# Local attention of a recurrent model, restaged from 32 steps of a head pair to 8 tiles of 128 tokens with all heads

## Chip, cores and metric

The kernel runs on one core of a Trainium2 chip. The metric is the device time of one launch in microseconds; less is better.

## The reference, cut

Eight sequences (batches) of 1024 tokens with 128 channels pass through: a recurrent block and a gated field block (together "block 0"), a full attention over the 1024 tokens, and two layers of local attention, each followed by an MLP. The change is in the local attention alone:

```python
HEADS = 8; DIM_HEAD = 64; WINDOW = 64; QK_SCALE = 8.0
h = shift_token(x)                      # half of the channels come from the token before
q, k, v = jnp.split(h @ wqkv, 3, axis=-1)
q = l2norm(q) * qs; k = l2norm(k) * ksc # norm over the 64 channels of a head
q, k = rotary_xpos(q, k)                # q*cos*scale + rotate_half(q)*sin*scale, k with 1/scale
# token i sees the keys j with i - 64 <= j <= i
sim = jnp.einsum('bhwid,bhwjd->bhwij', bq * QK_SCALE, bk)
attn = jax.nn.softmax(jnp.where(mask, -big, sim), axis=-1)
out = jnp.einsum('bhwij,bhwjd->bhwid', attn, bv)
x = x + o @ wo                          # then shift, layer norm, w1, a * gelu(g), w2
```

## The kernel before, in words

Each engine has one program, in order, and semaphores between them. A loop runs over the batches 0 to 6, and batch 7 is written out after it. One turn of the loop has: the values of the full attention (`middle_part`, L514), local layer 0, local layer 1, and the similarities of the next batch (`similarities`, L502), which begin when that batch's sines (`trig`, written by ACT) are there and need the layers' `y_done` from their third step on. The code is float32 throughout but for the mask.

Block 0 of the next batch is worked in between. `block0` is a generator on each engine. Its PE part has 95 places, its ACT part about 99. Each `next(aside, None)` in the layers' programs issues the work of one place. Before the change a turn has 96 such places: 8 in the middle part, and in each layer 16 in the projections, 18 in the attention steps and 10 in the tail (output projection and MLP). Batch 7 has no asides, since there is no next batch. Block 0 of batch 0 runs alone at the start.

A local layer of channels-by-tokens has these stages.

- Projections, `JOBS` = 8 (4 head pairs by 2 halves of 512 tokens). PE makes q, q with its halves swapped, k and k swapped (L552, two-pass float32 matmuls of 512 columns; each call stands in the trace as two records), and one tile of v (L547). DVE multiplies each of the four by its rotary table and scale (L1243). ACT squares q and k. PE sums the squares over a head with `pair_ones` (L558) and `head_ones` (L563). ACT takes Ln and Exp of the sums. POOL adds the two parts of q and of k (L1355, L1357), and DVE scales k (L1233). The norm of q is kept in `rn_q`.
- Attention, `STEPS` = 32 (4 head pairs by 8 tiles of 128 queries with 192 keys). PE puts the mask into two score banks (L580) and adds the scores of the two heads (L583, one head in each half of the array's rows). DVE takes the row maximum (L1255, L1259). ACT makes one Exp for each head, with scale, bias and accumulated sum. DVE takes the reciprocal (L1272), POOL scales the weights (L1365), PE turns them (L598, four 128x128 transposes), ACT and DVE by turns copy them out (L1265), PE multiplies them with v (L611, one head in each half of the array's columns), DVE copies the output (L1277).
- Tail: the output projection `wo` (L627), layer norm, the MLP (L654, L660) with Gelu.

SP loads `layer_w` for each layer after the output projection of the one before, and `mlp_w` and `lvec` after `y_done`.

## Time and profile before

| | |
|---|---|
| median of 3 runs | 3751.25 us (3749.68 to 3751.38) |
| time of the profiled execution | 3754.52 us, span 3752.7 us |
| mean granted clock of TensorE | 0.926 |
| busy share PE, DVE, ACT, POOL | 84%, 55%, 49%, 23% |
| one turn of the loop | 452.5 us (644 to 1097 us in the trace) |

Busy time of PE is the time in which some matmul is in flight. The granted clock is 1.00 at 2.4 GHz and 0.50 at 1.2 GHz. A row of a timeline merges neighbouring instructions of one kind: its time runs from the first start to the last end, with the count behind the x.

### The profile page before, as it was taken

The page shows a single profiled execution, that of the slowest core. Times are in us where ns is not written, and L with a number is a line of the kernel's source. Part 1 is how long each engine was busy: PE and PEld are TensorE (multiplying, and loading weights), DVE is VectorE, ACT ScalarE, POOL GpSimd, SP SyncE. Part 2 cuts the span into 40 slices and gives each one's busy share as a digit, 9 for nine tenths or more (in the row PEclk, how much of TensorE's full clock was granted, in tenths as well). Part 3 has the DMA queues.
Part 4 walks back from the last instruction along what each step waited for, and adds up shares of the span by engine and source line. Part 5 has one row for each costly group of instructions (what it writes and reads, how often), then busy time and mean ns, then how long its engine had stood idle before and what let it go on. Part 6 is the DMA issues. An engine that isn't in the chain of part 4 may idle for free.

```text
span 3752.7 us, 48261 instructions
## 1 busy us (share of the span) xinstructions
PE 3152.2 (84%) x15856; PEld 1704.8 (45%) x15856; DVE 2072.1 (55%) x4981; ACT 1854.4 (49%) x3937; POOL 854.7 (23%) x804
## 2 busy tenths in 40 slices
PE   3588897988878899788988889888897988979897
PEld 1254453544535445444444444444454544535444
DVE  3346465565546565475654746546465565554554
ACT  2237454464535555355543655437454374543443
POOL 0013130231302223032230313213131131302231
PEclk7798998989989999889999899998998989989999
DMA  1000000100000000100001000010000100000000
GB/s 50 0 29 1 23 1 1 35 1 23 1 32 4 3 21 1 35 1 18 7 1 35 1 20 4 1 35 1 23 1 1 35 1 23 1 1 29 18 7 6
DMA packets 25402, 49.95 MB, mean 13 GB/s; under 512 B 3888, under 2 KB 20656, under 8 KB 22832
## 3 DMA queue, kind: packets, MB, share of 16 engines
q1 hardware_dynamic: 25136, 46.58, 3.7%
q8 instruction: 145, 2.38, 0.3%
q14 instruction: 121, 0.99, 0.1%
HBM read 42.38 MB, written 4.19 MB: 12 GB/s over the span
## 4 chain that ended last, share of the span: by engine, by line
PE 63%; DVE 15%; ACT 14%; issue 5%; POOL 2%; SPq 0%; ACTq 0%; DVEq 0%; DMA 0%; POOLq 0%
PE ps L552 10%; PE ps L342 7%; PE ps L502 6%; PE ps L598 5%; PE ps L611 5%; PE ps L654 4%; PE ps L583 4%; ACT p_win L698 3%; PE ps L627 3%; DVE top_s L1255 3%; PE ps L558 3%; PE ps L547 2%; PE ps L514 2%; PE ps L348 2%; PE ps L660 2%
## 5 line engine op out<-in xcount | busy, mean ns | idle before, releaser
L698 ACT ACTIVATE p_win<-ps,neg_top,rn_q 128x192 f32<-128x192 f32 x1024 | 514.1, 508 | 530.3 <-DVE neg_top L1259 530.0
L1365 POOL TENSOR_TENSOR p_win<-p_win,rden 128x384 f32<-128x384 f32 x512 | 437.1, 854 | 936.6 <-DVE rden L1272 936.6
L1355 POOL TENSOR_TENSOR big<-work 128x512 f32<-128x512 f32 x128 | 163.0, 1274 | 1676.2 <-DVE work L1243 1675.9
L552 PE MATMUL ps<-h_s,layer_w 128*128 128x512 f32 x1024 | 488.4, 601 | 4.0 <-ACT h_s L698 4.0
L1255 DVE TENSOR_REDUCE top_s<-ps 128x2 f32<-128x384 f32 x512 | 284.3, 555 | 320.9 <-PE ps L583 316.7
L598 PE MATMUL ps<-const,p_win 128*128 128x128 f32 x1920 | 329.8, 293 | 137.2 <-ACT work L698 95.9
L1243 DVE SCALAR_TENSOR_TENSOR work<-ps,lvec,rotary_table 128x512 f32<-128x512 f32 x512 | 359.7, 741 | 19.7 <-PE ps L552 5.9
L611 PE MATMUL ps<-work,v_win 128*64 128x128 f32 x3840 | 332.8, 290 | 20.4 <-DVE ff L1277 20.4
L598 PEld LDWEIGHTS ps<-const,p_win 128*128 128x128 f32 x1920 | 208.4, 145 | 270.5 <-POOL p_win L1365 196.7
L583 PE MATMUL ps<-big 64*128 64x192 f32 x2048 | 329.2, 401 | 0.0
L552 PEld LDWEIGHTS ps<-h_s,layer_w 128*128 128x128 f32 x1024 | 185.7, 190 | 202.6 <-issue 195.9
L698 ACT ACTIVATE ff<-ps 128x512 f32<-128x512 f32 x256 | 152.8, 597 | 237.5 <-DVE work L1243 236.5
L611 PEld LDWEIGHTS ps<-work,v_win 128*64 128x64 f32 x3840 | 206.6, 138 | 110.4 <-issue 86.6
L580 PE MATMUL ps<-mask 128*128 128x192 bf16 x1024 | 182.8, 263 | 66.3 <-ACT p_win L698 65.9
L1357 POOL TENSOR_TENSOR work<-work 128x512 f32<-128x512 f32 x128 | 195.0, 1523 | 94.9 <-DVE work L1243 94.9
L502 PE MATMUL ps<-e_a,e_b 128*128 128x512 f32 x256 | 145.1, 651 | 79.8 <-ACT v_c L698 79.8
L1265 DVE COPY work<-ps 128x512 f32<-128x512 f32 x256 | 176.9, 691 | 60.7 <-PE ps L598 60.6
L1277 DVE COPY ff<-ps 128x128 f32<-128x128 f32 x512 | 147.0, 287 | 114.5 <-PE ps L611 109.9
L583 PEld LDWEIGHTS ps<-big 64*128 64x128 f32 x2048 | 165.9, 198 | 89.4 <-issue 89.4
L698 ACT ACTIVATION_READ_ACCUMULATOR p_win<-ps,neg_top,rn_q 128x1 f32 x1024 | 201.2, 196 | 0.0
L698 ACT ACT_TABLE_LOAD x150 | 192.4, 1283 | 2.7
L654 PE MATMUL ps<-big,mlp_w 128*128 128x512 f32 (+1 forms) x384 | 191.5, 644 | 0.0
(210 smaller groups left out, 4750.9 us busy)
## 6 DMA issues: line engine op xcount, KB each, us to landing
layer_w<-in_layers SPq DMA_DIRECT2D x16, 1536.0 KB, 7.1
mlp_w<-in_mlps SPq DMA_DIRECT2D x16, 533.0 KB, 5.6
x_in<-in_x SPq DMA_DIRECT2D x8, 512.0 KB, 4.6
out<-work SPq DMA_DIRECT2D x8, 512.0 KB, 3.8
rotary_table<-in_table SPq DMA_DIRECT2D x1, 2048.0 KB, 10.0
front_w<-in_front SPq DMA_DIRECT2D x1, 1408.0 KB, 5.7
work<-in_mask SPq DMA_DIRECT2D x1, 256.0 KB, 4.6
lvec<-in_lvecs SPq DMA_DIRECT2D x16, 6.5 KB, 6.0
```

What stands on the lines that cost most here:

```text
L342: last = mm(ps[0:rows, bank + c, :], lhsT, rhs[:, c * HALF:(c + 1) * HALF], start=start, stop=stop)
L502: last = mm(ps[:, (n + 2) % 4, :], kf[:, kt * P:(kt + 1) * P], qf[:, c * HALF:(c + 1) * HALF], start=(f == 0), stop=(f == 1))
L552: mm(ps[:, kind, :], wqk[:, kind, hp, :], cols, start=True, stop=True).then_inc(qk4_ps.sem, 1)
L583: last = mm(ps[:, bank + e, 0:KEYS], q_rot[rows, hp, m * P:(m + 1) * P], k_rot[rows, hp, m * P:m * P + KEYS], start=False, stop=True)
L598: last = nc.tensor.transpose(ps[:, 4, (2 * e + ch) * P:(2 * e + ch + 1) * P], p_win[:, n % 4, e, ch * P:(ch + 1) * P], ident)
L611: last = mm(ps[e * DH:(e + 1) * DH, 5, 0:P], v_win[:, m - 1 + ch, 2 * hp + e, :], pt_win[:, n % 3, e, ch, :], start=(ch == 0 or m == 0), s ...
L654: last = mm(ps[0:n, 2 * (u % 3) + k, :], w1[:, o:o + n], ln_c[:, c * HALF:(c + 1) * HALF], start=True, stop=True)
L698: return nc.scalar.activation(out, in_, func, **more)
L1243: stt(rot[:, i % 2, kind, :], ps[:, kind, :], lv(scale), table[:, kind, c * HALF:(c + 1) * HALF], ALU.mult, ALU.mult).then_inc(rotated.sem, 1)
L1255: nc.vector.tensor_reduce(top_s[:, n % 4, :], ps[:, 2 * (n % 2):2 * (n % 2) + 2, 0:KEYS], axis=AX, op=ALU.max).then_inc(s_top.sem, 1)
L1357: add(rot[:, i % 2, 2, :], rot[:, i % 2, 2, :], rot[:, i % 2, 3, :], ALU.add).then_inc(k_sum.sem, 1)
L1365: add(p, p, rden[:, (n - 1) % 4, :].rearrange("p (e u) -> p e u", u=1).broadcast_to((P, 2, KEYS)), ALU.mult).then_inc(p_norm.sem, 1)
```

## The change

The layer has 10 slots (`SLOTS = NT + 2`) in place of the 8 projection jobs and 32 steps. Slot n projects q and k of the 128 tokens of tile n for all heads (tokens on the partitions, 512 columns each, banks 0 and 1), rotates and norms them, and makes v. It turns q and k of tile n-1 to channels-by-tokens and makes the scores of tile n-1. It turns the weights of tile n-2 and multiplies them with v. Swapped copies of q and k are no longer projected: DVE reads the other half of each head from the bank (`rotate`). The norms come from a DVE sum over squares instead of matmuls with ones, and POOL scales q and k by them. The queries of a tile are taken as two groups of 64 with exactly 128 keys each, so that all eight heads' scores of a tile lie in banks 3 and 4 (128x128 a head). ACT makes eight Exp of 128x128 for a tile with a bias and an accumulated sum, without the scale from `rn_q`. One POOL operation of 128x1024 scales the weights of all heads. ACT alone makes the copies out of the banks: q, k, v, turned weights (two of 128x512), output (one of 128x512).

A copy of v shifted by 64 tokens, `v_shift`, is made by 15 DMAs a layer from SP (128 KB each), each after `v_sb2` of its tile. `layer_w` comes in three DMAs without the swapped weights. `lvec` of both layers is loaded once at the start. The rotary tables are multiplied by the scales and turned once: 8 items (one DVE operation of 128x1024, eight transposes, one ACT copy), in between the places of block 0 of batch 0. There are four asides a slot, so a turn has 108 places: 8, then 40 and 10 for each layer. The middle part, the tail and block 0 are as they were.

```diff
-for i in range(JOBS + 1):
...
-            mm(ps[:, kind, :], wqk[:, kind, hp, :], cols, start=True, stop=True).then_inc(qk4_ps.sem, 1)
...
-        mm(ps[:, 5, :], pair_ones, squares[:, (i - 1) % 2, 1, :], start=True, stop=True)
...
-for n in range(STEPS + LAG):
-    if n < STEPS:
-        scores(n)
-    if TURN <= n < STEPS + TURN:
-        turn_p(n - TURN)
-    if n >= LAG:
-        values(n - LAG)
-    if n % 8 in STEP_SLOTS:
-        next(aside, None)
+def project(i):
+    cols = h_s[:, i * P:(i + 1) * P]
+    if i:
+        pe.wait_ge(rotated.sem, rotated.at(li, i))
+    mm(ps[:, 0, :], cols, wq, start=True, stop=True).then_inc(qk_tile.sem, 1)
+    mm(ps[:, 1, :], cols, wk, start=True, stop=True).then_inc(qk_tile.sem, 1)
+def turn_qk(i):
+    pe.wait_ge(v_sb2.sem, v_sb2.at(li, i + 1))
+    if i >= 2:
+        pe.wait_ge(o_sb.sem, o_sb.at(li, i - 1))
+    pe.wait_ge(rot_done.sem, rot_done.at(li, i + 1))
+    for kind, bank in enumerate((5, 2)):
+        for hp in range(PAIRS):
+            last = nc.tensor.transpose(ps[:, bank, hp * P:(hp + 1) * P],
+                                       rot[:, i % 2, (kind * PAIRS + hp) * P:(kind * PAIRS + hp + 1) * P], ident)
+        last.then_inc(qk_turned.sem, 1)
+def mask_bank(i, bank):
+    mm(ps[:, bank, :], ident16, band_mask if i else first_mask, start=True, stop=False)
+def scores(i):
+    for hp in range(PAIRS):
+        for bank, e, u in ((3, 0, 0), (3, 1, 1), (4, 1, 0), (4, 0, 1)):
+            rows = slice(e * DH, (e + 1) * DH)
+            last = mm(ps[u * DH:(u + 1) * DH, bank, hp * P:(hp + 1) * P],
+                      q_rot[rows, hp, u * DH:(u + 1) * DH],
+                      k_rot[rows, hp, i * P + u * DH:i * P + u * DH + P], start=False, stop=(hp == PAIRS - 1))
+    last.then_inc(s_ps.sem, 1)
+def turn_p(i):
+    pe.wait_ge(p_norm.sem, p_norm.at(li, i + 1))
...
+def values(i):
...
+    for hp in range(PAIRS):
+        for a, e, u in ((0, 0, 0), (0, 1, 1), (1, 1, 0), (1, 0, 1)):
+            last = mm(ps[e * DH:(e + 1) * DH, 2, hp * P + u * DH:hp * P + (u + 1) * DH],
+                      v_win[:, i, 2 * hp + e, :] if u else v_shift[:, shift_slot(i), 2 * hp + e, :],
+                      p_turned[:, a, hp * P + u * DH:hp * P + (u + 1) * DH], start=True, stop=True)
+for n in range(SLOTS):
+    if n < NT:
+        project(n)
+    next(aside, None)
+    if 1 <= n <= NT:
+        turn_qk(n - 1)
+        if n >= 2:
+            pe.wait_ge(p_sb.sem, p_sb.at(li, n - 1))
+        mask_bank(n - 1, 3)
+    if n < NT:
+        if n:
+            pe.wait_ge(qk_sb.sem, qk_sb.at(li, 2 * n - 1))
+        mm(ps[:, 5, :], h_s[:, n * P:(n + 1) * P], wv, start=True, stop=True).then_inc(v_ps2.sem, 1)
+    if 1 <= n <= NT:
+        pe.wait_ge(qk_sb.sem, qk_sb.at(li, 2 * n))
+        mask_bank(n - 1, 4)
+        scores(n - 1)
+    next(aside, None)
+    if n >= 2:
+        turn_p(n - 2)
+    next(aside, None)
+    if n >= 2:
+        values(n - 2)
+    next(aside, None)
...
+def norms(i):
...
+    fn(ssq[:, i % 2, :], ssq[:, i % 2, :], ACT.Ln, scale=2.0 ** 20).then_inc(rn_ln.sem, 1)
...
+    fn(rn[:, i % 2, :], ssq[:, i % 2, :], ACT.Exp, bias=cst("ln_1024"), scale=-0.5).then_inc(rn_ex.sem, 1)
+def exps(i):
+    act.wait_ge(s_neg.sem, s_neg.at(li, i + 1))
+    for r in range(HEADS):
+        last = fn(p_win[:, i % 2, r * P:(r + 1) * P], ps[:, 3 + r // PAIRS, (r % PAIRS) * P:(r % PAIRS + 1) * P], ACT.Exp,
+                  bias=neg_top[:, i % 2, r:r + 1], accum_out=den[:, i % 2, r:r + 1])
+    last.then_inc(p_sb.sem, 1)
+for n in range(SLOTS):
+    if n < NT:
+        square(n)
+    next(aside, None)
+    if 1 <= n <= NT:
+        take_qk(n - 1)
+    if n < NT:
+        take_v(n)
+    next(aside, None)
+    if n < NT:
+        norms(n)
+    if n >= 2:
+        take_p(n - 2)
+    next(aside, None)
+    if n >= 2:
+        take_o(n - 2)
+    if 1 <= n <= NT:
+        exps(n - 1)
+    next(aside, None)
...
+def rotate(i):
+    half = DH // 2
...
+    tt(cos_part, by_head(both(0)), by_kind(0, i, 0, DH), ALU.mult)
+    if i:
+        dve.wait_ge(rot_sum.sem, rot_sum.at(li, i))
+    for lo, hi in ((0, half), (half, DH)):
+        last = tt(sin_part[:, :, :, lo:hi], by_head(both(0))[:, :, :, half - lo:DH - lo], by_kind(2, i, lo, hi), ALU.mult)
+    last.then_inc(rotated.sem, 1)
+for n in range(SLOTS):
+    if n >= 2:
+        sums_of_weights(n - 2)
+    if n < NT:
+        rotate(n)
+        sums_of_squares(n)
+    next(aside, None)
+    next(aside, None)
+    if 1 <= n <= NT:
+        tops(n - 1)
+    next(aside, None)
+    next(aside, None)
...
+def weights(i):
+    p = by_head(p_win[:, i % 2, :], P)
+    pool.wait_ge(p_den.sem, p_den.at(li, i + 1))
+    add(p, p, each(rden[:, i % 2, :], P), ALU.mult).then_inc(p_norm.sem, 1)
+def rotation(i):
+    pool.wait_ge(rotated.sem, rotated.at(li, i + 1))
+    add(rot[:, i % 2, :], rot[:, i % 2, :], rot_sin, ALU.add).then_inc(rot_sum.sem, 1)
...
+    add(r, r, each(rn[:, i % 2, :], DH), ALU.mult).then_inc(rot_done.sem, 1)
```

The rest of the diff is buffers, semaphores, `take_qk`, `take_v`, `take_p`, `take_o` and `square` (ACT copies or squares of 128x512), `sums_of_squares` and `tops` (DVE reductions over 128x1024) and host packing.

## Rows read from the trace of the kernel before

**Rows 1.** The page's engine line (busy time, share of the span, instructions).
```profile
PE 3152.2 (84%) x15856; PEld 1704.8 (45%) x15856; DVE 2072.1 (55%) x4981; ACT 1854.4 (49%) x3937; POOL 854.7 (23%) x804
```

**Rows 2.** Windows: stretch, its length, busy per engine, granted clock, DMA share, GB/s.
```profile
644.00:697.00 53.00, 49.69 (x221) 30.63 (x221) 14.21 (x56) 17.09 (x27) 0.00 (x0) 0.96 0.18 62
697.00:852.00 155.00, 134.08 (x771) 73.86 (x770) 105.70 (x220) 97.03 (x218) 52.90 (x48) 0.93 0.00 1
...
894.00:1044.00 150.00, 137.83 (x797) 76.14 (x798) 91.53 (x230) 84.60 (x208) 54.71 (x52) 0.98 0.01 5
1044.00:1097.00 53.00, 34.33 (x100) 16.73 (x98) 30.14 (x75) 20.53 (x25) 0.00 (x0) 0.83 0.00 0
3411.00:3540.00 129.00, 114.89 (x713) 65.33 (x711) 77.70 (x194) 65.62 (x187) 46.76 (x48) 0.96 0.00 1
...
3707.00:3740.00 33.00, 24.63 (x61) 11.14 (x62) 11.81 (x35) 8.52 (x12) 0.00 (x0) 0.90 0.00 0
```

**Rows 3.** Timeline of PE where batch 1 ends (start, us, engine, line).
```profile
1097.13 2.07 PE L502 MATMUL ps<-e_a,e_b 128*128 128x512 f32 x2 [10.02 <-ACT v_c L698]
```

**Rows 4.** Timeline of PE: one attention step, then a pair of projection calls.
```profile
775.06 0.34 PE L580 MATMUL ps<-mask 128*128 128x192 bf16 x2
775.33 0.60 PE L583 MATMUL ps<-big 64*128 64x192 f32 x4
775.86 0.66 PE L598 MATMUL ps<-const,p_win 128*128 128x128 f32 x4
776.44 0.67 PE L611 MATMUL ps<-work,v_win 128*64 128x128 f32 x8
...
1000.57 1.98 PE L342 MATMUL ps<-z_c,front_w 128*128 128x512 f32 x4
```

**Rows 5.** Groups of ACT: xcount, busy us, mean ns, idle before.
```profile
L698 ACT ACTIVATE p_win<-ps,neg_top,rn_q 128x192 f32<-128x192 f32 x1024 | 514.1, 508 | 530.3 <-DVE neg_top L1259 530.0
L698 ACT ACTIVATE ff<-ps 128x512 f32<-128x512 f32 x256 | 152.8, 597 | 237.5 <-DVE work L1243 236.5
L698 ACT ACTIVATE k_c<-ps,vec 128x1024 f32<-128x1024 f32 x24 | 26.8, 1115 | 68.8 <-PE ps L342 68.6
L698 ACT ACTIVATE k_c<-ps 128x1024 f32<-128x1024 f32 x16 | 16.4, 1024 | 14.5 <-PE ps L342 14.5
L698 ACT ACTIVATE log_a<-mean_var,const 128x8 f32<-128x8 f32 x40 | 12.0, 299 | 116.2 <-DVE mean_var L1005 116.2
```

**Rows 6.** Timeline of ACT: two weight rows that follow each other.
```profile
1011.14 0.51 ACT L698 ACTIVATE p_win<-ps,neg_top,rn_q 128x192 f32<-128x192 f32 x1
...
1011.63 0.51 ACT L698 ACTIVATE p_win<-ps,neg_top,rn_q 128x192 f32<-128x192 f32 x1
```

**Rows 7.** Groups of DVE and POOL.
```profile
L1117 DVE TENSOR_TENSOR e_a<-e_a,ps 128x1024 f32<-128x1024 f32 x24 | 29.1, 1214 | 9.3 <-PE ps L342 8.5
L1292 DVE TENSOR_TENSOR y<-y,ps 128x512 f32<-128x512 f32 x16 | 11.0, 687 | 51.2 <-PE ps L627 51.2
L1049 DVE TENSOR_REDUCE mean_c<-xn 128x1 f32<-128x1024 f32 x8 | 9.7, 1208 | 0.0
L1272 DVE RECIPROCAL rden<-den 128x2 f32<-128x2 f32 x512 | 84.5, 165 | 57.5 <-ACT p_win L698 55.3 <-issue 2.2
L1347 POOL TENSOR_TENSOR k_c<-k_c 128x1024 f32<-128x1024 f32 x8 | 15.2, 1894 | 136.1 <-ACT k_c L698 136.1
L1365 POOL TENSOR_TENSOR p_win<-p_win,rden 128x384 f32<-128x384 f32 x512 | 437.1, 854 | 936.6 <-DVE rden L1272 936.6
```

**Rows 8.** Windows inside attention: its start in batch 1, its middle in batch 7.
```profile
758.00:765.00 7.00, 3.37 (x16) 1.32 (x14) 3.53 (x9) 5.92 (x12) 0.81 (x1) 0.50 0.00 0
3486.00:3530.00 44.00, 37.53 (x332) 23.16 (x332) 27.13 (x89) 25.20 (x87) 15.80 (x20) 1.00 0.01 1
```

**Rows 9.** Timeline of PE at the start of attention in batch 1.
```profile
757.54 1.01 PE L583 MATMUL ps<-big 64*128 64x192 f32 x4
```

**Rows 10.** DMA issues: count, KB each, median us from issue to landing.
```profile
mlp_w<-in_mlps SPq DMA_DIRECT2D x16, 533.0 KB, 5.6
```

More of the change, by code:

```diff
@@ new lines, in turn_p @@
+                def turn_p(i):
+                    pe.wait_ge(p_norm.sem, p_norm.at(li, i + 1))
+                    for a, bank in enumerate((2, 5)):
+                        if a:
+                            pe.wait_ge(v_sb2.sem, v_sb2.at(li, min(i + 3, NT)))
+                        for hp in range(PAIRS):
+                            last = nc.tensor.transpose(ps[:, bank, hp * P:(hp + 1) * P],
+                                                       p_win[:, i % 2, (a * PAIRS + hp) * P:(a * PAIRS + hp + 1) * P], ident)
+                        last.then_inc(pt_ps.sem, 1)
@@ L625, in layer_part @@
+                pe.wait_ge(o_sb.sem, o_sb.at(li, NT))
                 for c in range(2):
@@ L670, in batch, with rotary_tables @@
                     pass
+            def rotary_tables():
+                for n in range(4 * LAYERS):
+                    yield
+                    bank = 2 * (n % 3)
+                    if n >= 3:
+                        pe.wait_ge(tab_sb.sem, n - 2)
+                    pe.wait_ge(tab_scaled.sem, n + 1)
+                    turn8(bank, lambda i: table_scaled[:, n % 4, i * P:(i + 1) * P]).then_inc(tab_ps.sem, 1)
+            rotary = rotary_tables()
             for _ in block0(0):
-                pass
+                next(rotary, None)
+            pe.wait_ge(tab_sb.sem, 4 * LAYERS)
             similarities(0, after=False)
```

409 lines of the change are left out of this document (154 added, 255 removed).

## The prediction, made before the changed kernel ran

> **What bounds the kernel now.** I read the page's engine line first: PE has a matmul in flight for 84% of the span, DVE and ACT work for half of it [rows 1]. That figure alone would say that PE binds, so the windows by stage come next [rows 2]. A turn of the loop is 53 us of full attention (644 to 697), 155 us of projections and attention of local layer 0, 42 us of its tail, 150 us for layer 1 and 53 us of its tail: 453 us, seven times. Batch 7 has the same layers without asides: 129 us for projections and attention, and 33 us for its last tail. The reader is to see that in those 129 us PE is in flight for 115 us, and that block 0 adds only 26 us (layer 0) and 21 us (layer 1), though it brings 31.4 us (97.0 - 65.6) and 19.0 us (84.6 - 65.6) of ACT work. The layers are bound by PE work and by the waits between engines together, and block 0 fills a part of these waits. The tail of layer 1 is 20 us longer than batch 7's; of this PE waits 10.02 us for `v_c`, the sines at the end of block 0 [rows 3].
>
> **Prices.** Two calls of 512 columns (four records) took 1.98 us, so 128 columns are 0.124 us; four transposes took 0.66 us, of which 0.16 us is then a tail; eight records of `values`, two at once on the column halves, took 0.67 us, 0.064 us each after the tail [rows 4]. From these: eight transposes 1.15 us, one call of 512 columns 0.95 us, a mask of 512 bf16 columns 0.3 us. An ACT copy or square of 128x512 is 0.6 us, two in a row 1.1 us; Ln and Exp of the norms 0.6 us together (0.299 us is the row of 8 columns) [rows 5]. A weight row (Exp and its sum, 192 columns) comes every 0.49 us [rows 6]. Dropping the scale pointer saves 0.09 us (1115 against 1024 ns for one pointer) and 64 fewer columns 0.05 us (427 ns for 512) [rows 5], so 0.35 us, eight with the end 3.0 us; if the pointer saves nothing, 3.6 us. DVE: 1024 columns out of a bank 1.21 us, 512 columns 0.69 us, a sum over 1024 columns 1.21 us, a tiny operation 0.165 us [rows 7]. POOL: 1024 columns 1.9 us by its row of that size, 2.3 us by the one with a broadcast operand (854 ns for 384) [rows 7]; I take 1.9 us where both operands are plain or small and 2.1 us for the weights.
>
> Not shown are 64-row by 64-column matmuls. `scores` has 16 calls, 32 records of 128 columns. As with the two halves at once they cost 32 x 0.06 + 0.16 = 2.1 us. If four quarters run at once 1.1 us; if one after the other 32 x 0.124 + 0.16 = 4.1 us. I take 2.1 us, the nearest row. `values` has 32 records of 64 columns on two column halves: 1.1 us if the halved columns count in full, 2.2 us if the weight loads set the pace; I take 1.8 us.
>
> The Trainium skill (TensorEngine Tiling, Gotcha 1: PSUM Pressure) says that tiles of the array in different rows are to write different PSUM banks and cannot use one bank at the same time. By that rule the first two `scores` of a head pair, which both write bank 3 from different row halves, would not overlap; the before kernel wrote its two heads to two banks, so no row here shows it. That would be the upper price and is the third rival.
>
> **A steady slot, walked without asides.** Time 0 is the end of the previous slot's last Exp. PE has projected tile n and turned q and k of n-1 while those Exps ran (2.0 + 1.15 us against 3.0 + 0.6 us of ACT). ACT squares to 1.1; DVE rotates (1.21 + 2 x 0.69) to 3.7, sums squares and clamps to 5.1; ACT norms to 5.8. Meanwhile ACT copies q to 1.65, k to 2.2; PE makes v from 1.65 to 2.6, ACT copies it to 3.3; PE puts the mask to 2.9 and scores to 5.0; four weights are turned at 5.7, eight at 6.2. The weights were scaled by POOL at 2.3. ACT copies turned weights from 5.8 to 6.9; PE `values` to 8.7; ACT output to 9.3; the maximum (DVE, 5.1 to 6.5) is long there; eight Exp to 12.3. A slot is 12.3 us. In it PE works 9.8 us, ACT 8.1, POOL 5.9, DVE 5.6: none is the bound, the round through all of them is. POOL's rotation of n (3.7 to 7.5) is hidden: q and k are turned after 10; if it were not, each us of it would count.
>
> The first Exps end 18 us after the start (2.6 squares, 5.2 rotated, 9.1 added and scaled, 10.9 copied, 13.8 scored, 15.2 maximum, 18.2). Seven slots follow, 86 us. After the last Exp come reciprocal, POOL 2.1, transposes, copies, values, output: 6.5 us. Together 111 us against 129. What goes is large in work: swapped projections, ones matmuls, 24 of 32 small DVE operations of each kind, DVE copies; most of it lay beside the chain.
>
> **Asides.** 34 places in the layer's first stage become 40. I scale what they add now: 26 x 40/34 = 31 us in layer 0, 21 x 40/34 = 25 us in layer 1. Their table loads stay about as they are, as Ln and Exp alternate with Gelu and Tanh a slot as they did a job. PE's block 0 has 95 places and a turn now 108, so it ends in the last attention slot of layer 1. That layer's tail has no asides but the last sines and comes near batch 7's 33 us: I take 38 us, 15 less. Layer 0's tail keeps its ten and its 42 us.
>
> **Clock.** The granted clock was 0.93, 0.98 and 0.96 in the three stages [rows 2]; 0.50 at the start of attention with PE in flight for 3.37 of 7 us, and 1.00 in its middle with 37.5 of 44 us [rows 8]. At the lower level the score group took 1.01 us [rows 9] against 0.60 [rows 4]. In a slot at the lower level v, mask, scores and turning end 3 us later and values 1.5 us later: 4.5 us, 36 us for a layer of eight slots. PE at 9.8 of 12.3 us plus asides is nearly as dense as now, but with one gap of 2 to 3 us before v. I take a tenth of the layer, +4 us.
>
> **The DMAs.** SP's 15 copies of v a layer wait on `v_sb2`; `mlp_w` is issued ahead of them, `layer_w` of the next layer behind them, after an output projection that comes later anyway. A copy is needed over a slot (12 us) after its tile; a load of 533 KB lands in 5.6 us [rows 10], a copy is 128 KB. Cost 0, hidden by that slot; without the cover `values` would wait the rest. `x_in` is ahead of them, the output DMA behind. The three loads of `layer_w` have a whole tail, 38 us.
>
> **The start.** 8 items of rotary tables among block 0's first places, which wait for one another anyway: 5 us taken, between 0 and 8 x 2.5 = 20 us.
>
> **Sum.** Layer 0: 111 + 31 + 4 = 146, 9 less. Layer 1: 111 + 25 + 4 = 140, 10 less, tail 15 less. A turn: 34 less, seven are 238. Batch 7: 115 against 129 twice, 28. Start 5 more. Saved 261 us of 3754.5, the profiled execution's own time: 3493. The median of runs is 3.3 us below that time, so 3490 us.
>
> **Rivals.**
> - *Asides vanish in the waits (3300 us).* ACT is idle 4.2 us a slot, 34 us a layer, more than the asides bring. If only half of their price stays, 27 us a turn go, 190 us. With `values` at 1.1 us another 0.7 x 8 x 16 = 90 us: 3200 to 3380. Against it: today's waits hide little of them, and ACT's asides stand in its strict order. Chance 0.25.
> - *The clock stays low (3860 us, slower).* The place is the gap of PE before v, when q is not yet copied; eight gaps a layer. At three quarters of the time low the layers take 27 us more in place of 4: 23 x 16 = 368 us. It decides when the low level holds over 20 of 36 parts, 55% of the stage (mean granted clock under 0.72), for then 16 us a layer are gone. For it: a share of 48% at the stage's start went with 0.50. Against: slow matmuls fill PE's own gaps. 3760 to 4000, chance 0.20.
> - *Scores one after the other (3730 us).* 4.1 us in place of 2.1: four weights are turned at 7.7 and not 5.8, 1.9 us a slot, 15 us a layer, 243 us. Most of the gain is gone. 3600 to 3760, chance 0.12.
> - *A small remainder*, 0.03, has `v_shift` late or POOL in the round.
> - The likeliest, 3490 with 3380 to 3600, has 0.40.
>
> That the change does not do what it says is no rival: it is a reordering of the whole stage.
>
> **Range and chances.** 3260 to 3820 leaves out about 0.06 below and 0.12 above. What a measurement of this kernel can tell from no change is about 0.2%, 7.5 us. Faster: 0.40 + 0.25 + 0.10 of the third rival = 0.75; same 0.04; slower 0.21.
>
> **What would show it.** The stage of batch 7 near 115 us and those of the loop near 146 and 140, the distance between first squares of two slots near 12.3 us in batch 7; eight Exp in 3.0 us; 32 `scores` records in 2.1 us and `values` in 1.8; granted clock of the stage over 0.9; PE's wait for `v_c` before the similarities gone and the second tail near 38 us; no wait of PE on a DMA. The prediction is wrong if a slot takes over 14 us without asides, if the clock is under 0.8 in the stage, or if asides add more than 40 us to a layer.

## The result, and the profile after

| | before | after |
|---|---|---|
| median of the runs on the same chip | 3751.32 us (3749.68 to 3754.04) | 3635.61 us (3630.61 to 3647.07, 4 runs) |
| ratio to before | | 0.9695, 95% interval 0.9671 to 0.9720 |
| profiled execution, its span | 3754.52 us, 3752.7 us | 3647.07 us, 3645.2 us |
| mean granted clock | 0.926 | 0.862 |
| one turn of the loop | 452.5 us | 441 us |

Faster by 116 us, less than half of the 261 us forecast. The engine line of the changed kernel answers to [rows 1]: PE fell from 84% to 68% of the span, and no other engine came near its old share.

```profile
PE 2487.4 (68%) x15664; PEld 1430.4 (39%) x15792; DVE 1773.8 (49%) x2929; ACT 1807.5 (50%) x4299; POOL 890.8 (24%) x420
```

The windows by stage of the changed kernel answer to [rows 2] (stretch, length, busy per engine, granted clock, DMA share, GB/s): middle part, layer 0's stage, its tail, layer 1's stage, its tail, all of batch 1; then layer 0's stage and the last tail of batch 7.

```profile
638.00:695.00 57.00, 50.58 (x221) 31.61 (x219) 16.57 (x59) 18.35 (x27) 0.00 (x0) 0.94 0.16 48
695.00:847.00 152.00, 94.96 (x775) 56.57 (x784) 82.91 (x90) 100.52 (x247) 54.15 (x24) 0.83 0.06 14
847.00:887.00 40.00, 32.95 (x96) 13.97 (x95) 16.91 (x41) 13.76 (x18) 0.00 (x0) 0.96 0.08 27
887.00:1042.00 155.00, 98.64 (x793) 61.61 (x802) 91.24 (x138) 82.16 (x233) 57.95 (x28) 0.88 0.07 17
1042.00:1079.00 37.00, 28.99 (x69) 12.89 (x69) 12.43 (x36) 12.57 (x16) 0.00 (x0) 0.86 0.00 0
3329.00:3443.00 114.00, 73.58 (x696) 48.25 (x704) 59.20 (x64) 61.42 (x210) 49.16 (x24) 0.81 0.08 18
3599.00:3635.00 36.00, 27.99 (x68) 12.39 (x67) 12.26 (x35) 8.51 (x12) 0.00 (x0) 0.86 0.00 0
```

Set the third window from below against [rows 2]. Batch 7's stage went from 129 to 114 us, as forecast (115). With block 0 in it the same stage takes 152 and 155 us where 146 and 140 were forecast and 155 and 150 stood before. The second tail fell from 53 to 37 us. PE has less to do, and the loop's stages got almost nothing of it. By differences of windows a turn is 3 less, 2 less, 5 more, 16 less, and 4 more in the middle part: 12 us less where 34 were forecast.

**What holds PE now.** Idle time of PE ahead of groups in layer 1's stage, 887 to 1042 us (behind the bars: busy time, mean ns, idle before and what ended it):

```profile
L608 PE MATMUL ps<-layer_w,h_s 128*128 128x512 f32 x16 | 8.9, 638 | 12.8 <-ACT big L706 12.8
L347 PE MATMUL ps<-xn,front_w 128*128 128x512 f32 x8 | 5.7, 847 | 4.4 <-ACT xn L706 4.4
L485 PE MATMUL ps<-front_w,xn 128*128 128x128 f32 x16 | 3.5, 406 | 4.6 <-ACT v_c L706 4.6
L353 PE MATMUL ps<-const,xn 128*128 128x128 f32 x8 | 2.0, 428 | 5.5 <-DVE xn L1150 5.5
L353 PE MATMUL ps<-const,e_b 128*128 128x128 f32 x8 | 2.0, 428 | 8.2 <-DVE e_b L1041 8.2
L353 PE MATMUL ps<-const,e_a 128*128 128x128 f32 x8 | 1.9, 416 | 5.0 <-DVE e_a L1186 5.0
L353 PE MATMUL ps<-const,z_c 128*128 128x128 f32 x8 | 1.6, 365 | 4.2 <-DVE z_c L1041 4.2
```

All but the first are products of block 0: with two of 1.0 us each they are 33.9 us in which PE stands at a place of block 0 for DVE or ACT. In layer 0's stage it is 22 us. In the kernel before, the same view of layer 1's stage has no such wait, and of layer 0's one of 0.2 us. In the kernel before, then, block 0's operands were ready when PE came to them. Now PE comes early and waits there in its own order, with the attention that is queued behind that place. What this costs, the experiments price; the waits alone do not tell it.

**A slot of batch 7.** Timeline of ACT (start, us): the output copies `take_o`, one a slot.

```profile
3371.56 0.60 ACT L706 ACTIVATE ff<-ps 128x512 f32<-128x512 f32 x1 [2.03 <-PE ps L591]
...
3383.76 0.60 ACT L706 ACTIVATE ff<-ps 128x512 f32<-128x512 f32 x1 [1.36 <-PE ps L591]
...
3395.94 0.60 ACT L706 ACTIVATE ff<-ps 128x512 f32<-128x512 f32 x1 [1.35 <-PE ps L591]
```

They are 12.20 and 12.18 us apart, against 12.3 forecast. The parts differ more. Timelines of PE, DVE and POOL in that slot:

```profile
3377.43 0.38 PE L562 MATMUL ps<-mask 128*128 128x512 bf16 x1
3377.74 1.10 PE L569 MATMUL ps<-big 64*64 64x128 f32 x32
3378.77 1.09 PE L581 MATMUL ps<-const,work 128*128 128x128 f32 x8
3382.54 0.24 PE L591 MATMUL ps<-big,v_shift 128*64 128x64 f32 x1 [2.67 <-ACT big L706]
```

```profile
3378.29 1.21 DVE L1274 TENSOR_REDUCE ssq<-big 128x16 f32<-128x1024 f32 x1
3379.54 1.30 DVE L1276 TENSOR_SCALAR ssq<-ssq 128x16 f32<-128x16 f32 x1
3380.75 1.21 DVE L1281 TENSOR_REDUCE top_s<-ps 128x8 f32<-128x1024 f32 x1
3381.99 1.50 DVE L1283 TENSOR_SCALAR neg_top<-top_s 128x8 f32<-128x8 f32 x1
```

```profile
3378.45 2.35 POOL L1387 TENSOR_TENSOR work<-work,big 128x1024 f32<-128x1024 f32 x1 [1.29 <-DVE big L1270]
3381.56 1.90 POOL L1391 TENSOR_TENSOR work<-work,rn 128x1024 f32<-128x1024 f32 x1 [0.76 <-ACT rn L706]
```

All 32 records of `scores` took 1.10 us, not 2.1 (so in 93 of the 128 tiles; in the other 35, at a granted clock of 0.50 to 0.56, they took 1.7 to 2.0 us); `values` took some 1.15 us (3382.54 to the end of its last record at 3383.70), not 1.8; eight Exp came every 0.34 us, 2.73 us, not 3.0. Against that, DVE's clamp of 16 columns took 1.30 us and the negation of 8 columns 1.50 us, not 0.165. The clamp starts while POOL's add runs and ends at 3380.84, 0.04 us after it; the negation ends at 3383.49, 0.03 us after POOL's scaling. The groups over the whole kernel:

```profile
L1276 DVE TENSOR_SCALAR ssq<-ssq 128x16 f32<-128x16 f32 x128 | 172.2, 1346 | 4.4
L1283 DVE TENSOR_SCALAR neg_top<-top_s 128x8 f32<-128x8 f32 x128 | 75.3, 589 | 4.4
L1287 DVE RECIPROCAL rden<-den 128x8 f32<-128x8 f32 x128 | 26.0, 203 | 456.4 <-ACT work L706 456.4
```

By the timelines all 128 clamps meet POOL's add and end within 0.04 us of its end. Of the 128 negations 45 meet no POOL operation, and these took 0.17 us; the other 83 took 0.81 us in the mean. The 64 of them that began while a POOL operation was running took 1.0 us and ended 0.03 us after it. In the slot shown ACT waits 2.64 us for the clamp before the norms, so the clamp is on the slot's path, some 1.1 us longer than summed; the cheaper `values` and Exp take 0.9 us off the same path. The cheaper scores and the longer negation lie beside it. So the slot came out right by errors of opposite sign.

### The profile page after: what moved, and what is told of

The parts are those of the page before. It is cut to its first block, busy times and chain, and to the rows that moved or that the text cites. A ratio compares the mean times of both kernels' runs of the same rounds, so it can differ in the third digit from the quotient of the medians.

```text
span 3645.2 us, 42934 instructions
## 1 busy us (share of the span) xinstructions
PE 2487.4 (68%) x15664; PEld 1430.4 (39%) x15792; DVE 1773.8 (49%) x2929; ACT 1807.5 (50%) x4299; POOL 890.8 (24%) x420
## 4 chain that ended last, share of the span: by engine, by line
PE 47%; ACT 27%; DVE 19%; issue 7%; SPq 0%; POOL 0%; DMA 0%; ACTq 0%; POOLq 0%; DVEq 0%
ACT work L706 8%; PE ps L347 7%; ACT big L706 6%; PE ps L507 6%; PE ps L650 5%; ACT L706 4%; PE ps L623 4%; PE ps L353 3%; PE ps L591 3%; PE ps L519 3%; PE ps L608 2%; DVE big L1270 2%; PE ps L656 2%; PE ps L569 2%; DVE ssq L1274 2%
## 5 line engine op out<-in xcount | busy, mean ns | idle before, releaser
L706 ACT ACTIVATE big<-ps 128x512 f32<-128x512 f32 x896 | 499.6, 610 | 534.6 <-PE ps L546 189.4
L1387 POOL TENSOR_TENSOR work<-work,big 128x1024 f32<-128x1024 f32 x128 | 300.8, 2350 | 1597.3 <-DVE big L1270 1597.3
L1383 POOL TENSOR_TENSOR work<-work,rden 128x1024 f32<-128x1024 f32 x128 | 248.9, 1945 | 760.5 <-DVE rden L1287 760.5
L706 ACT ACTIVATE work<-ps,neg_top 128x128 f32<-128x128 f32 x1024 | 359.1, 383 | 29.3 <-DVE neg_top L1283 29.1
L608 PE MATMUL ps<-layer_w,h_s 128*128 128x512 f32 x256 | 166.4, 736 | 282.9 <-ACT big L706 282.4
L1391 POOL TENSOR_TENSOR work<-work,rn 128x1024 f32<-128x1024 f32 x128 | 281.2, 2197 | 183.3 <-ACT rn L706 183.3
L591 PE MATMUL ps<-big,v_shift 128*64 128x64 f32 x2048 | 170.2, 244 | 128.0 <-ACT big L706 128.0
L706 ACT ACTIVATION_READ_ACCUMULATOR work<-ps,neg_top 128x1 f32 x1024 | 229.0, 224 | 0.0
L546 PE MATMUL ps<-layer_w,h_s 128*128 128x512 f32 x256 | 171.4, 758 | 24.8 <-ACT s_att L706 10.5
L1276 DVE TENSOR_SCALAR ssq<-ssq 128x16 f32<-128x16 f32 x128 | 172.2, 1346 | 4.4
L569 PE MATMUL ps<-big 64*64 64x128 f32 x4096 | 171.2, 315 | 0.7 <-issue 0.7
```

The source lines that it names most:

```text
L546: mm(ps[:, 0, :], cols, wq, start=True, stop=True).then_inc(qk_tile.sem, 1)
L569: last = mm(ps[u * DH:(u + 1) * DH, bank, hp * P:(hp + 1) * P], q_rot[rows, hp, u * DH:(u + 1) * DH], k_rot[rows, hp, i * P + u * DH:i * P ...
L591: last = mm(ps[e * DH:(e + 1) * DH, 2, hp * P + u * DH:hp * P + (u + 1) * DH], v_win[:, i, 2 * hp + e, :] if u else v_shift[:, shift_slot( ...
L608: mm(ps[:, 5, :], h_s[:, n * P:(n + 1) * P], wv, start=True, stop=True).then_inc(v_ps2.sem, 1)
L706: return nc.scalar.activation(out, in_, func, **more)
L1276: ts_(ssq[:, i % 2, :], ssq[:, i % 2, :], 1e-24, None, ALU.max).then_inc(sq_cl.sem, 1)
```

## Experiments

Stages below are from the start of the first q projection to the first product of `wo`, in the profiled execution; those of the loop are means over batches 1 to 6. A turn is the distance of layer 1's starts over the same batches. In the changed kernel: layer 0 151.6, layer 1 154.7, batch 7 114.2, turn 440.6 us. Every ratio is to the kernel before, run on the same chip; that kernel took 3751 to 3758 us on the chips used, so times of two kernels from different chips compare to some 6 us.

**1. Without the clamp.** `Ln` takes a tiny constant as its bias in place of the lower bound on the sums.

```diff
-    dve.wait_ge(sq_sum.sem, sq_sum.at(li, i + 1))
-    ts_(ssq[...], ssq[...], 1e-24, None, ALU.max).then_inc(sq_cl.sem, 1)
-    fn(ssq[...], ssq[...], ACT.Ln, scale=2.0 ** 20)
+    fn(ssq[...], ssq[...], ACT.Ln, bias=cst("tiny"), scale=2.0 ** 20)
```

> The clamp of the 16 sums of squares on VectorE is left out and its wait with it; the Ln on ScalarE takes the small constant as its bias, as in the kernel before. In the changed kernel the clamp of 128x16 took 1346 ns (mean of 128), eight times the 165 ns that I had priced, and it stands between the sums and the norms, for which ScalarE waits. Theory P (VectorE's small operation from and to the SBUF stands still while GpSimd works): the slot of batch 7 falls from 12.2 us by 1.1 to 1.3 us, its stage of 114 us by 8 to 10 us, the whole kernel by 16 x 8 = 130 us or more. Theory N (the norms were not on the path in the loop, where asides fill it): batch 7 gains 8 to 10 us a layer, the stages in the loop under 3 us, the whole 20 to 60 us.

3616.47 us, ratio 0.963 (0.9614 to 0.9646). The same three windows, of the kernel without the clamp:

```profile
681.00:833.00 152.00, 96.67 (x778) 55.66 (x780) 78.66 (x82) 100.95 (x246) 55.03 (x24) 0.83 0.06 14
874.00:1026.00 152.00, 101.91 (x801) 63.00 (x802) 82.48 (x129) 83.33 (x233) 59.04 (x28) 0.88 0.07 17
3302.00:3408.00 106.00, 71.44 (x704) 45.13 (x704) 44.91 (x56) 62.85 (x210) 49.18 (x24) 0.89 0.09 20
```

Eight slots lose 8 us where no block 0 stands in them (114 to 106, with the granted clock at 0.89 in place of 0.81), 0 in layer 0 and 2 in layer 1 of the loop, as Theory N had it. A stage of the loop is therefore not "empty slots plus a price of the asides", which is how the forecast summed it.

**2. VectorE's first place ahead of its attention work**, where PE and ACT have theirs.

```diff
 for n in range(SLOTS):
+    next(aside, None)
     ...
     rotate(n)
     sums_of_squares(n)
     next(aside, None)
-    next(aside, None)
```

> VectorE works the first of the four asides of a slot at the slot's start, ahead of the reciprocal, where it now waits for the Exps, and not behind the sums of squares. Theory W (in the loop TensorE stands still because its four places of block 0 follow each other closely and wait for VectorE's and ScalarE's places of the same slot; such waits are about 21 us in layer 0 and 32 us in layer 1): results of VectorE come earlier, these waits fall by a third to a half and a turn of the loop by 8 to 20 us, the whole by 60 to 140 us; batch 7, which has no asides, stays at 114 us. Theory C (what asides cost in the loop is their work and a low clock): within 15 us of the changed kernel.

3610.11 us, ratio 0.9612 (0.9595 to 0.963); stages 149.4 and 151.7, batch 7 114.4. Both stages of the loop have a part of it, where there are places, and batch 7 has none. The 25 us lie between the two theories: a turn is 4.8 us shorter, where Theory W wanted 8 to 20. PE's waits at places of block 0 fell from 21.6 to 17.5 us in layer 0's stage and from 33.9 to 30.2 in layer 1's.

**3. Filling for the clock.** Four more mask products a slot, into a bank that is overwritten, in PE's gap before v.

```diff
+    for _ in range(4):
+        mm(ps[:, 4, :], ident16, band_mask, start=True, stop=True)
     mm(ps[:, 5, :], h_s[:, n * P:(n + 1) * P], wv, start=True, stop=True)
```

> Four extra mask matmuls of 512 bf16 columns a slot are put into score bank 4, in the gap in which TensorE waits for the copy of q (the mask proper overwrites them). They do nothing but keep TensorE working, 0.9 us at the full clock. Theory C (the granted clock of 0.81 to 0.88 in the stage costs time): the granted clock of the stage rises over 0.92 and the stage falls by 4 to 8 us, the whole by 60 to 120 us. If the clock does not matter, or does not rise: no change or up to 40 us slower, as the filling itself delays turned weights.

3638.37 us, ratio 0.9688 (0.9672 to 0.9705). The granted clock of the execution rose from 0.862 to 0.878, in batch 7's stage from 0.81 to 0.85. The time did not move, but neither did the clock reach the 0.92 that was expected. The run does not show that the clock is free: four executions of one kernel (run 10 below) lie between 3625.32 us at 0.868 and 3646.28 us at 0.861. The filling may have cost what it gave back.

**4. 34 places in a stage, as before.** The fourth place of a slot only in slots 0 to 3, on all engines.

```diff
-    next(aside, None)
+    if n < 4:
+        next(aside, None)
```

> The last aside of slots 4 to 9 is left out on every engine, so a stage has 34 places as before the change and not 40; block 0 then reaches into the tail of layer 1 again. Theory M (I took the work of block 0 off the tail of layer 1, but did not count it in the stage into which it moved): the stage of layer 1 falls from 155 by 8 to 15 us, the tail of layer 1 rises from 37 to about 50 us, the turn stays within 5 us. If the 40 places are a gain in themselves (work hidden in the stage that was bare in the tail), a turn is longer by 8 to 15 us and the whole by 60 to 100 us.

3696.70 us, ratio 0.9841 (0.9824 to 0.9857). Layer 1's stage 145.7, 9.0 less; its tail 53 again; layer 0's 152.4. The work of block 0 that the 40 places move out of the tail into layer 1's stage costs that stage 9 us, which the forecast did not count there though it counted 15 us out of the tail. The move is still a gain: without it a turn takes 449.3 us, 8.7 more, and the whole 61 us more. Theory M was right on the stage and the tail, and wrong on the turn. Layer 0's price does not depend on 34 or 40 places at all, although PE's waits at places of block 0 in its stage are 12.2 us here and 21.6 us with 40. At before's own number of places the changed kernel's stages still take 152.4 and 145.7 us.

**5. PE's second and third place behind the values.**

```diff
     scores(n - 1)
-    next(aside, None)
     turn_p(n - 2)
-    next(aside, None)
     values(n - 2)
+    next(aside, None)
+    next(aside, None)
     next(aside, None)
```

> On TensorE the second and third aside of a slot move behind the values of the slot, so that scores, turned weights and values follow each other and no place of block 0 can hold them up; the fourth stays. Theory W (in the loop TensorE stands at places of block 0 that wait for VectorE or ScalarE, about 32 us in layer 1 in the changed kernel and under 1 us in the kernel before, and what is queued behind them waits too): the waits of ScalarE for turned weights and values fall, the stage of layer 1 falls by 5 to 15 us, that of layer 0 by 3 to 8, the whole by 50 to 150 us. Theory S (ScalarE's own order is the path in the loop, TensorE's waits are spare time): under 30 us either way. Batch 7 has no asides and stays at 114 us.

3661.76 us, ratio 0.9747 (0.9731 to 0.9763), slower than the changed kernel; stages 154.3 and 154.5. The edit was expected to gain 50 to 150 us if PE's waits bound the stages. The waits at places of block 0 did fall, from 21.6 to 15.8 us in layer 0's stage and from 33.9 to 25.2 in layer 1's, and neither stage became shorter by more than 0.2 us. Run 8 has the third place late alone, which gains 34 us, so it is the late second place that costs. That later service of block 0 is the reason is argued and not shown.

**6. Three edits together**: those of 1 and 2, and only PE's third place behind the values (edit T of run 8).

> Three edits together: no clamp on VectorE, VectorE's first aside at the slot's start, and TensorE's third aside behind the values. Alone the first gave 20 us and the second 25 us in the median. If the three hold up different things, 3560 to 3590 us; if they all shorten the same wait, near 3600 us.

3481.78 us, ratio 0.9277 (0.926 to 0.9293). Windows of this kernel in batch 1:

```profile
661.00:807.00 146.00, 95.83 (x776) 54.78 (x778) 74.68 (x81) 101.18 (x247) 54.02 (x24) 0.83 0.07 14
848.00:989.00 141.00, 99.00 (x800) 59.71 (x800) 82.26 (x129) 82.88 (x231) 58.17 (x28) 0.90 0.08 19
```

PE's waits at places of block 0 in layer 1's stage fell from 33.9 to 19.6 us. The whole gains 154 us over the changed kernel, far more than the 45 to 75 that were expected; the first two edits alone gave 19 and 25 us. Run 8 looks for the rest.

**7. Gelu and Tanh of block 0's front replaced in both kernels** by Relu and Identity, so that these layers of block 0 compute something else. ScalarE's table loads in layer 0's stage fall with it from 19 to 4 in the changed kernel and from 16 to 5 in the kernel before.

> The same replacement of Gelu and Tanh in block 0 in the kernel before the change: 17 loads a turn are gone, 10 of them in the stage of layer 0 (13 us of ScalarE). ScalarE waited 28 us for the row maxima there. If the kernel before hides its asides in such waits, the stage of layer 0 falls from 155 by under 6 us, less than half of the loads; if it pays for them too, by 10 to 13 us.

> A part of the computation is changed: in block 0 each Gelu is a Relu and the Tanh of the three cycles is an Identity with a small scale, on the same elements, so that ScalarE's tables stay and about 16 table loads of 1.28 us a turn are gone, 15 of them in the stage of layer 0 (19 us of ScalarE). Theory S (ScalarE's strict order is the path in the changed kernel, so that each us of it in the asides counts in full): the stage of layer 0 falls from 152 by 15 to 19 us. Theory W (the waits of TensorE are): by 5 us or less. The stage of layer 1 has one load less or as many and stays.

Before: 3713.83 us, one run, layer 0's stage 5 us shorter, while ScalarE's busy time in it fell by 15 us (97.2 to 82.6). After: 3575.93 us, one run, 11.9 us shorter (139.7), between the 5 and the 15 of the two theories, and layer 1's, which has few such loads, not (156.6). ScalarE's busy time in layer 0's stage fell by 20 us here (100.5 to 80.3). A microsecond of ScalarE counts for more in layer 0's stage than it did: 0.6 against 0.35 us.

**8. PE's third place late, alone, and then in pairs.** The same edit as in 6.

> The changed kernel with one statement moved: in a slot of the loop TensorE issues its third place of block 0 behind the values of tile n - 2 instead of ahead of their turns, so that a block-0 product that waits for VectorE or ScalarE holds nothing of that slot's attention but the output. Two earlier runs bear on it: the second and third place both late cost 26 us (3661.8 against 3635.6), and the third late together with no clamp and VectorE's place early gained 154 us (3481.8), where the two others alone gained 19 and 25. Theory P (the place itself holds up ScalarE's and GpSimd's next step, whatever the rest does): 20 to 50 us faster than the changed kernel, near 3600, and nothing in batch 7, where there are no asides (stage 114). Theory C (the waits are coupled: what the late place frees on TensorE is taken up again by the wait of ScalarE and VectorE on the clamp and on VectorE's own place): within 15 us of 3635, the loop's stages at 152 and 155 within 3 us.

3601.27 us, ratio 0.9573 (0.9543 to 0.9604); stages 151.8 and 149.1. Layer 0 has nothing of it, layer 1 5.6 us.

> The changed kernel without the clamp of the sums of squares (ScalarE's logarithm takes the tiny constant as a bias in its place) and with TensorE's third place of block 0 behind the values. Without the clamp alone the time was 3616.5, and with both edits and VectorE's place early 3481.8. If the clamp and the late place are the pair that works together, most of the 154 us are here: 3500 to 3540, with stages of about 148 and 142 in the loop. If VectorE's early place is the one that was missing, it is near the sum of the single edits: 3600 within 20 us. Batch 7's stage is 106 in either case, since only the clamp counts there.

3562.29 us, ratio 0.9487 (0.947 to 0.9505); 152.0 and 145.6.

> The changed kernel with VectorE's first place of a slot ahead of its attention work and TensorE's third place behind the values, the clamp kept. Alone they gave 25 and 34 us. All three edits gave 154, the pair of clamp and TensorE's place 73, so 56 us beyond that pair and VectorE's 25 are unassigned. Theory P (one pair carries them: TensorE's place only pays when VectorE has fed it in time): 100 to 125 us faster than the changed kernel, 3510 to 3535. Theory R (all three waits stand in one ring, and a clamp that GpSimd holds still closes it): near the sum, 60 to 75 us, 3560 to 3575.

3562.14 us, ratio 0.9487 (0.9469 to 0.9505); 149.3 and 145.7.

> The changed kernel without the clamp and with VectorE's first place of a slot ahead of its attention work, TensorE's places as they were. Alone the edits gave 19 and 25 us. Theory P (the interaction belongs to VectorE's and TensorE's places): near the sum, 3590 within 10 us. Theory D (both edits relieve VectorE and so help each other): 80 to 100 us faster than the changed kernel, 3535 to 3555. Batch 7's stage is 106 in either case.

3524.22 us, ratio 0.9383 (0.936 to 0.9406); 145.6 and 146.8, batch 7 107.6.

| edits | layer 0 | layer 1 | turn |
|---|---|---|---|
| none | 151.6 | 154.7 | 440.6 |
| clamp (C) | 151.6 | 152.4 | 437.5 |
| VectorE's place (V) | 149.4 | 151.7 | 435.8 |
| PE's place (T) | 151.8 | 149.1 | 434.9 |
| C, T | 152.0 | 145.6 | 431.2 |
| V, T | 149.3 | 145.7 | 429.5 |
| C, V | 145.6 | 146.8 | 426.1 |
| C, V, T | 146.0 | 141.2 | 419.3 |

(C, V and T name the clamp's removal, VectorE's first place early and PE's third place late.) In layer 1 the three nearly add: 2.3 + 3.0 + 5.6 = 10.9 us alone, 13.5 together. In layer 0 T does nothing, C alone nothing, V 2.2, C and V together 6.0. So what three small edits give together beyond their sum is for the most part between the two that relieve VectorE: of the turn, C and V take 14.5 us together and 7.9 alone, V and T 11.1 and 10.5. Of the whole time, C and T took 73 us together (53 alone), V and T 73 (60), C and V 111 (45). C and T were expected to give 95 to 135 us or the sum, and gave neither; C and V gave more than the 80 to 100 expected.

**9. The negation as a two-input operation**, in the kernel of 6 (maxima by -1 by a column of ones).

```diff
-    ts_(neg_top[...], top_s[...], -1.0, None, ALU.mult)
+    stt(neg_top[...], top_s[...], -1.0, v_att[:, :, D:D + 1], ALU.mult, ALU.mult)
```

> The kernel of the three edits together (3481.8 us) with the negation of the row maxima written as a two-input operation of VectorE (the maxima by -1 by a column of ones in SBUF) instead of the one-input form. The one-input form took 478 ns a time there, 128 times, against 165 ns of an undisturbed small operation: 0.3 us too much, in each slot between the maxima and the first exponential. Theory S (the one-input form is held while GpSimd is at work, the two-input form is not): the negation takes under 250 ns and each stage of 8 slots is 1 to 2 us shorter, 15 to 30 us in all, 3455 to 3467. Theory W (any small operation of VectorE is held alike): the mean stays at 400 to 600 ns and the time within 6 us of 3481.8.

**10. The clamp as a two-input operation**, in the changed kernel.

```diff
-    ts_(ssq[...], ssq[...], 1e-24, None, ALU.max)
+    stt(ssq[...], ssq[...], 1e-24, ssq[...], ALU.max, ALU.max)
```

> The changed kernel with its clamp of 128x16 written as a two-input operation of VectorE (the larger of the sums, the constant and the sums again) instead of the one-input form, which took 1346 ns a time. Theory S (the one-input form is held while GpSimd is at work): under 300 ns a time, batch 7's stage at 107 instead of 114 and the whole near that of the kernel without the clamp, 3616 within 8 us. Theory W (any small operation of VectorE next to GpSimd is held alike): above 1 us a time, stage 114 and 3635 within 6 us. A split, in which operations with two inputs are held and the clamp's duration rises above 1.4 us, would speak against S as well.

3483.61 us, ratio 0.9271 (0.9255 to 0.9286), and 3635.23 us, ratio 0.9677 (0.9649 to 0.9705): both unchanged from 3481.78 and 3635.61. The groups of VectorE in these two kernels:

```profile
L1281 DVE SCALAR_TENSOR_TENSOR neg_top<-top_s,v_att 128x8 f32<-128x8 f32 x128 | 61.6, 481 | 4.4
```

```profile
L1276 DVE SCALAR_TENSOR_TENSOR ssq<-ssq 128x16 f32<-128x16 f32 x128 | 172.4, 1347 | 4.5
```

Theory S fell: the one-input forms took 478 and 1346 ns, and both forms are held alike.

**11. ScalarE's third place behind the eight Exp**, in the kernel of 6.

```diff
     take_p(n - 2)
-    next(aside, None)
     take_o(n - 2)
     exps(n - 1)
+    next(aside, None)
     next(aside, None)
```

> The kernel of the three edits together (3481.8 us) with ScalarE's third place of a slot moved behind the eight exponentials, next to the fourth. Its attention work of a slot from the logarithm to the last exponential then needs one table, and places 3 and 4 share another, so of the 19 table loads in layer 0's stage (1.28 us each) some 4 to 6 go. Theory A (ScalarE's order bounds layer 0's stage, in which taking 12 us of loads away gave 12 us): layer 0's stage 4 to 8 us shorter, seven times, 3425 to 3455. Theory B (block 0's own chain bounds it, and TensorE's next place then waits for ScalarE's third): no gain or a loss, 3475 to 3520.

3689.04 us, ratio 0.9815 (0.9795 to 0.9836). Table loads did fall, by 35 in the whole kernel (219 to 184), and the time rose by 207 us, far beyond the loss that Theory B allowed; layer 0's stage 164.3, layer 1's 151.8. PE in layer 0's stage of this kernel, some of the places where it now waits 5 to 7 us a time:

```profile
L347 PE MATMUL ps<-z_c,front_w 128*128 128x512 f32 x12 | 9.2, 914 | 11.8 <-ACT v_c L706 6.9 <-DVE z_c L1077 4.9
L410 PE MATMUL ps<-k_c,front_w 128*64 128x512 f32 x8 | 4.0, 1088 | 5.9 <-ACT k_c L706 5.9
L347 PE MATMUL ps<-xn,const 128*128 128x512 f32 x4 | 3.7, 1084 | 5.9 <-ACT e_a L706 5.9
L392 PE MATMUL ps<-g,front_w 64*128 64x1 f32 x2 | 0.6, 360 | 5.1 <-ACT g L706 5.1
```

In the kernel of 6 these rows have 6.0, 1.2, 1.2 and 0.3 us of idle time.

**12. ScalarE's fourth place ahead of the eight Exp**, in the kernel of 6.

```diff
     take_o(n - 2)
-    exps(n - 1)
     next(aside, None)
+    exps(n - 1)
```

> The kernel of the three edits together (3481.8 us) with ScalarE's fourth place of a slot ahead of the eight exponentials instead of behind them. Moving the third place behind the exponentials cost 207 us. Theory B (block 0's chain bounds the stages, and each place of ScalarE that is 3 us earlier helps it): 40 to 120 us faster, 3360 to 3440. Theory E (the exponentials are themselves on the attention's path, and a place ahead of them holds them back for the wait of block 0): slower, 3500 to 3600. In batch 7 nothing changes, stage 106.

3452.88 us, ratio 0.9183 (0.9156 to 0.9209), the fastest kernel of the study; stages 145.3 and 136.2. The gain, 29 us, is below the 40 that Theory B asked for, but of its sign.

**13. Empty slots.** No place of block 0 in any slot of the changed kernel; what is left of it runs after layer 1.

> The changed kernel with no places of block 0 in the slots of the loop on any engine: they stand in the outputs of layer 0, in the tails, and the rest behind layer 1. If the places alone are what lengthens the stages of batches 0 to 6, both stages come down to batch 7's 114 us within 2, at a granted clock like batch 7's 0.81; if the lower filling costs by the clock, or if something else of the middle of the kernel (transfers of weights, the window values) costs too, they stay at 118 or above. The turn grows, since block 0 then runs with nothing beside it: block 0 before the loop took some 225 us, against the 78 us that the places cost in the two stages now, so the whole is 4200 to 4500 us.

4119.47 us, one run, below the 4200 to 4500 expected; its stages in batch 1 (layer 0, layer 1) and in batch 7:

```profile
750.00:865.00 115.00, 76.44 (x705) 48.44 (x706) 59.83 (x65) 60.45 (x208) 49.57 (x24) 0.81 0.08 18
910.00:1027.00 117.00, 78.62 (x702) 48.59 (x704) 62.46 (x66) 61.59 (x209) 51.08 (x24) 0.79 0.10 23
3804.00:3917.00 113.00, 74.69 (x704) 46.70 (x703) 58.89 (x64) 61.35 (x209) 49.15 (x24) 0.84 0.08 18
```

The means over the loop are 114.6 and 116.4 us. The places alone lengthen the stages: 151.6 - 114.6 = 37.0 us in layer 0 and 154.7 - 116.4 = 38.3 us in layer 1.

## Why the prediction was wrong

**The size of the gain, wrong.** Forecast 3490 us, measured 3635.6, inside the range. The step that failed is the term "Asides": 26 x 40/34 = 31 us in layer 0 and 21 x 40/34 = 25 us in layer 1. Measured against empty slots they are 37.0 and 38.3 us: 6 and 13 us more, 19.3 us a turn, 135 of the 154 us missing between the forecast's 3493 and the profiled 3647. The empty slots themselves, 114.6 and 116.4 us, are the 115 of the forecast within 1.4 us.

The step had two faults.
- *Work moved, counted on one side.* PE's block 0 was said to end in layer 1's last slot, and 15 us were taken off the tail (16 came). What this work costs in layer 1's stage stood nowhere but in the factor 40/34, 4 us. Run 4 gives it as 9 us.
- *A price carried over from a kernel with another bound.* Before, block 0 lay in waits beside a PE in flight for 89% of batch 7's stage (114.9 of 129 us). At the same 34 places the changed kernel pays 37.8 us (152.4 - 114.6) and 29.3 (145.7 - 116.4) where 26 and 21 were paid [rows 2]. PE now reaches many places before their operands exist, and its wait there holds the attention queued behind it: 0.2 us of such waits before, 22 and 34 us after. That these waits are the whole reason is not shown: in run 4 layer 0's fell to 12.2 us and in run 5 both fell (15.8 and 25.2), and no shorter stage came of it there. Runs 7, 8, 11 and 12 price parts of it. ScalarE's table loads of block 0 cost layer 0 about 12 us now and 5 before. The orders of VectorE and PE cost 2.3 us in layer 0 and 9.0 in layer 1 (V and T in the table). And ScalarE's own order counts: in the kernel of 6 one place later costs 207 us, another place earlier gains 29. These parts are not independent of each other, so they are not added up.

Run 1 is the shortest refutation of the sum: with a slot 1 us shorter the loop's stages should have lost 8 us each, and they lost 0 and 2.

**The slot, right in sum, wrong in its parts.** 12.19 against 12.3 us, and batch 7's stage 114 against 115 with the clock term. That is in part luck. The clock term too was small: a granted clock of 0.81 is the low level for 38% of the stage, not a tenth, and by the forecast's own price of 36 us that is an estimated 14 us, not 4; cheaper parts would then have paid for it. The parts were off. The price of a tiny DVE operation, 0.165 us, was taken from [rows 7], a reciprocal that meets a POOL operation in only 7 of its 512 cases. Clamp and negation measured 1.35 and 0.59 us. Scores, values and Exp were 1.0, 0.65 and 0.3 us cheaper than summed. That POOL's rotation would be hidden was wrong in a way that the forecast did not look for: it holds no one by a wait, but it holds DVE's next operation.

The Trainium skill (SBUF — State Buffer, SBUF: two separate sides) says that VectorE and GpSimd share a port pair as an exclusive lock: an operation of VectorE in a 2-port mode, or one with two SBUF inputs while the GpSimd operation reads SBUF, waits out a GpSimd operation that began first. The trace agrees: 128 of 128 clamps end within 0.04 us of GpSimd's end. Runs 9 and 10 agree too (481 and 1347 ns with two inputs). VectorE's reductions are not held: the sum over 1024 columns, begun 0.16 us before the same GpSimd add, keeps its 1208 ns, and the 30 row maxima that began well inside a GpSimd operation took 1.19 to 1.23 us. The forecast had the clamp start right behind POOL's rotation and gave it the undisturbed price.

**Tails, start.** Second tail 37 us (38 forecast), first 40 (42), the start 6.5 us more in the profiled execution (251.8 against 245.3 us to the first projection of layer 0). The 5 us forecast are not confirmed by that, since runs with the same start lie between 242 and 252 us. PE's wait of 10.02 us for `v_c` [rows 3] is gone. The middle part is 4 us longer, which was not forecast. Two parts of it: the 512-column product ahead of the stage took 3.51 us (1.98 before) in a window of clock 0.89, and q's projection waited 1.49 us for ACT behind it.

**The DMAs.** Cost 0, right: no wait of PE on a DMA in the stages, and a copy of `v_shift` lands in 2.3 us.

**The rivals.** *Asides vanish in the waits*: the reverse, they cost more. *The clock stays low*: 0.83, 0.88 and 0.81 in the stages, lower than the 0.9 forecast but above the 0.72 at which it would decide. What it cost in all stays open: 35 of 128 groups of `scores` ran at the lower level, run 3 raised the clock a little without gain, yet executions of one kernel spread by 20 us with it. *Scores one after the other*: no, 1.10 us for 32 records. This was the rival that the Trainium skill (TensorEngine Tiling, Gotcha 1: PSUM Pressure) speaks for. By that rule at most one row tile of each bank could be at work at a time, so with two banks the price was two at once, 2.1 us, and not the 4.1 us of all in turn. Measured were four at once, 1.10 us: here row tiles that write the same bank at different partitions did overlap, so the measurement decides against the rule.

**What stays open.** Block 0 still costs 38 us in layer 0's stage of the kernel of 6 (146.0 against 107.7 in its batch 7) and 34 in layer 1's (141.2 against 106.9). In the changed kernel it was 37 and 38, so the three edits shortened the empty slots and layer 1's price, and left layer 0's price as it was. How much of that is ScalarE's work and how much order was not separated. Nor is it shown why C and V give 6 us together in layer 0 and C nothing without V.

## What to carry to other kernels

A stage that carries interleaved work is not "the empty stage plus a price known from another kernel". When a change takes the bound away from the engine that hid that work, read again on the new walk who reaches each interleaved place first and what stands queued behind it; and where work leaves one stage, write it down in the one it enters. Try an empty-slot version early (run 13): it separates the two in one run. After such a change small edits can be worth more than the change itself: one small operation removed and three places moved took 3635.6 us to 3452.9, from a ratio of 0.9695 to 0.9183, while no single one of them gave more than 34 us.

## What the runs showed of the hardware

- A VectorE operation of 8 or 16 columns took 0.17 us alone and up to 1.82 us when a GpSimd operation of 1024 columns had begun before it. In the changed kernel all such cases (128 clamps, 64 negations) ended within 0.04 us of GpSimd's end, and the form with two inputs was held alike (481 and 1347 ns).
- It goes the other way as well: in seven cases each, GpSimd's scaling (1.90 us) took 3.15, 3.19 and 3.76 us where one of block 0's first three scans on VectorE was in flight when it began.
- 64x64 quarters of TensorE ran four at a time: 32 records of 128 columns in 1.10 us at a granted clock of 1.00, two of the four writing one bank at different partitions.
